# Gated cross-attention and expert layer in one launch: inverse roots in PSUM, an earlier first attend, own operands for the last pair, and all pairs' sums on VectorE

## The edit

- `wk` gets three buffers of split operands (two before) and `wk_raw` four (two before); POOL splits a `wk` chunk ahead of a left operand's chunk.
- The inverse root (`rstd_of`) works in free PSUM columns instead of in SBUF, and so does the row maximum.
- `art` is split in slot 11 instead of slot 12; `attend(0, 0)` comes after chunk 0 of slot 13 instead of after chunk 1; four of the seven output operands `bt` are loaded and split earlier.
- In the first pair the scores of pair 2 come right after `experts_in(0, 1)`, the transposes of z later, and the transpose of the second normalized sequence has bank 6.
- The last pair has operands `zs_end` of its own and more banks, and its order of products is new.
- All sums of a pair are made by DVE, some over 2 or 3 quarters in one operation; POOL makes none, and ACT no longer copies P5.

```diff
-        wk = at("wk", 80, [P, 2, 2, H2], f32r)
-        wk_raw = at("wk_raw", 96, [P, 2, H2])
+        wk = at("wk", 80, [P, 3, 2, H2], f32r)
+        wk_raw = at("wk_raw", 96, [P, 4, H2])
...
+        zs_end = at("zs_end", 128, [P, 7, 2, 2, P], f32r)
...
+        def norm_bank(p):
+            return {0: 0, 1: 7}.get(p, 4)
+        def zt_bank(p, i):
+            return {0: (2, 5), NPAIR - 1: (4, 2)}.get(p, (4, 5))[i]
+        def xt_bank(p, i):
+            return 6 if (p, i) == (1, 1) else 2 * i
-        def o_banks(m):
+        def o_banks(m, p=0):
+            if p == NPAIR - 1:
+                return {P1: 3, P2: 4, P7: 5, P6: 2, P5: 0, P4: 1, P3: 6}[m]
+            if p == NPAIR - 2:
+                return {P1: 7, P7: 5, P2: 6, P6: 0, P5: 1, P4: 6, P3: 7}[m]
             return {P1: 7, P7: 5, P2: 6, P6: 7, P5: 5, P4: 6, P3: 7}[m]
... POOL
             for n in range(12, 16):
+                split_wk(n)
                 split_left(0, P1, n - 12, q11)
-                split_wk(n)
...
-                if k == 2:
-                    split_cn(0, 1)
-                if k == 5:
-                    split_cn(0, 0)
+            split_cn(0, 1)
+            split_cn(0, 0)
...
-                    if p < NPAIR - 1:
-                        pool.wait_ge(op1_set, q + 1)
-                        tt(x_of(q, 0, 0), x_of(q, 0, 0), o_p1[:], ALU.add).then_inc(v11_set, 1)
...
-                    tt(o_e[:], o_u2[:], o_e[:], ALU.add).then_inc(ou3_set, 1)
-                    tt(x_of(q, 0, 1), x_of(q, 0, 1), o_u2[:], ALU.add).then_inc(v12_set, 1)
-                    pool.wait_ge(ou3_set, q + 1)
-                    tt(x_of(q, 1, 0), x_of(q, 1, 0), o_e[:], ALU.add).then_inc(v21_set, 1)
-                    own.done(tt(x_of(q, 1, 1), x_of(q, 1, 1), o_e[:], ALU.add))
-                    ...
-                    tt(x_of(q, 0, 1), x_of(q, 0, 1), o_y[:], ALU.add).then_inc(v12_set, 1)
-                    tt(x_of(q, 1, 1), x_of(q, 1, 1), o_y[:], ALU.add).then_inc(o22_set, 1)
... ACT
+                if s == 11:
+                    act.wait_ge(art_in, 32)
+                    act.wait_ge(c_done, 15)
+                    split_art(range(4))
                 if s == 12:
-                    act.wait_ge(art_in, 32)
-                    split_art(range(3))
...
+            for m in (P1, P7, P2, P6):
+                split_bt(m)
             square(0, 0)
...
-                    act.wait_ge(o_done, o_count(q, P5))
-                    copy(o_y[:], ps[:, o_banks(P5), :], oy_set)
... DVE
-            def take_ou2(p):
-                dve.wait_ge(o_done, o_count(p, P6))
-                ...
-                tt(o_u2[:], ps[:, o_banks(P6), :], o_p1[:], ALU.add).then_inc(ou2_set, 1)
...
+            def add_p1(q):
                 dve.wait_ge(op1_set, q + 1)
+                row = x_of(q, 0).rearrange("p (h n) -> p h n", h=2)
+                tt(row, row, o_p1[:].unsqueeze(1).to_broadcast([P, 2, H2]), ALU.add).then_inc(v11_set, 1)
+            def add_p7(q):
+                dve.wait_ge(oe_set, q + 1)
+                own.done(tt(o_e[:], o_e[:], o_p1[:], ALU.add))
+                row = x_of(q, 1).rearrange("p (h n) -> p h n", h=2)
+                tt(row, row, o_e[:].unsqueeze(1).to_broadcast([P, 2, H2]), ALU.add).then_inc(v21_set, 1)
+            def add_p6(q):
+                dve.wait_ge(o_done, o_count(q, P6))
+                ...
+                to = xs[q % 3][:].rearrange("p i (h n) -> p (i h) n", h=2)[:, 1:4, :]
+                tt(to, ps[:, o_banks(P6, q), :].unsqueeze(1).to_broadcast([P, 3, H2]), to, ALU.add)\
+                    .then_inc(ou2_set, 1)
+            def add_p5(q):
+                ...
+                to = xs[q % 3][:, :, H2:D]
+                tt(to, ps[:, o_banks(P5, q), :].unsqueeze(1).to_broadcast([P, 2, H2]), to, ALU.add)\
+                    .then_inc(o22_set, 1)
... the pair loop on DVE
                 gate_z(p, 0)
-                if p + 1 < NPAIR:
-                    if p >= 1:
-                        take_o11(p - 1)
-                    top_scores(p, 1)
-                    gate_z(p, 1)
-                    if p >= 1:
-                        take_ou2(p - 1)
-                    split_xnt(p + 1, 0)
-                    if p >= 1:
-                        take_o21(p - 1)
+                if p >= 1:
+                    add_p1(p - 1)
+                    take_o11(p - 1)
+                top_scores(p, 1)
+                gate_z(p, 1)
+                if p >= 1:
+                    add_p7(p - 1)
+                    add_p6(p - 1)
+                split_xnt(p + 1, 0)
+                if p >= 1:
+                    add_p5(p - 1)
+                    add_p4(p - 1)
... TensorE
-                    if s == 13 and k == 1:
+                    if s == 13 and k == 0:
+                        pe.wait_ge(c21_set, Q4 * NPR - 2)
+                        attend(0, 0)
                         pe.wait_ge(c21_set, Q4 * NPR)
-                        attend(0, 0)
                         attend(0, 1)
... the pair loop on TensorE, as it is after the change
+                pe.wait_ge(x1_set, 2 * (p + 1) + 1)
+                experts_in(p, 1)
+                if p == 0:
+                    pe.wait_ge(pt_lo, 2)
+                    scores(2)
+                if p >= 1:
+                    pe.wait_ge(x1_set, 2 * (p + 1) + 2)
+                    out_product(q, P7)
+                    out_product(q, P2)
+                    pe.wait_ge(op1_set, q + 1)
+                    out_product(q, P6)
+                pe.wait_ge(zg_set, 2 * p + 1)
+                transpose_xn(p + 1, 0)
+                if p >= 1:
+                    pe.wait_ge(oe_set, q + 1)
+                    out_product(q, P5)
+                    pe.wait_ge(o11_set, q + 1)
+                    out_product(q, P4)
+                if p > 0:
+                    pe.wait_ge(zg_set, 2 * p + 2)
+                transpose_xn(p + 1, 1)
+                if p >= 1:
+                    pe.wait_ge(ou2_set, q + 1)
+                    out_product(q, P3)
+                    pe.wait_ge(pt_lo, p + 2)
+                    transpose_z(p, 0)
+                    pe.wait_ge(o22_set, q + 1)
+                    transpose_z(p, 1)
```

More of the change, by code:

```diff
@@ L163, in gated_xattn_moe @@
         c_cols = little("c_cols", [P, NT])
-        rs1 = little("rs1", [P, 4, NT])
-        rs2 = little("rs2", [P, 4, 2])
-        row_max = little("row_max", [P, 2])
+        rs_work = little("rs_work", [P, 2, NT])
+        rs1 = little("rs1", [P, NT])
+        rs2 = little("rs2", [P, 2])
         neg_max = little("neg_max", [P, 2])
@@ L214, in gated_xattn_moe @@
             sem(n) for n in ("zt_done", "zr_set", "zc_raw", "zc_hi", "zc_lo"))
-        o_done, op1_set, oe_set, oy_set, ou2_set, ou3_set, v11_set, v21_set, v12_set = (
-            sem(n) for n in ("o_done", "op1_set", "oe_set", "oy_set", "ou2_set", "ou3_set", "v11_set", "v21_set",
-                             "v12_set"))
+        o_done, op1_set, oe_set, ou2_set, v11_set, v21_set = (
+            sem(n) for n in ("o_done", "op1_set", "oe_set", "ou2_set", "v11_set", "v21_set"))
         o11_set, o22_set, o21_set, o12_set = (sem(n) for n in ("o11_set", "o22_set", "o21_set", "o12_set"))
@@ L285, in load_wk @@
             def load_wk(n):
-                if n >= 2:
-                    sp.wait_ge(wk_lo, n - 1)
-                    sp.wait_ge(v_acc, n - 1)
+                if n >= 4:
+                    sp.wait_ge(wk_lo, n - 3)
+                    sp.wait_ge(v_acc, n - 3)
                 half, k = divmod(n, KD)
-                sp.dma_start(wk_raw[:, n % 2, :], wk_d[k * P:(k + 1) * P, half * H2:(half + 1) * H2])\
-                    .then_inc(wk_in[n % 2], 16)
+                sp.dma_start(wk_raw[:, n % 4, :], wk_d[k * P:(k + 1) * P, half * H2:(half + 1) * H2])\
+                    .then_inc(wk_in[n % 4], 16)
             for k in range(KD):
@@ L382, in _ @@
                         load_c(t)
-                if s in (9, 10):
-                    for t in ((11, 12, 13), (14,))[s - 9]:
+                if s == 9:
+                    for t in range(11, 15):
                         sp.wait_ge(c_done, t - 3)
@@ L402, in _ @@
                         load_cn(0, 0)
+                        load_bt(P1)
+                        load_bt(P7)
+                        sp.wait_ge(sl_done, Q4 * 12)
+                        load_bt(P2)
+                        load_bt(P6)
                     sp.wait_ge(c22_set, 4 * (pr + 1))
@@ L552, in _ @@
                    ALU.subtract).then_inc(ar_lo, 1)
-                if k == 2:
-                    split_cn(0, 1)
-                if k == 5:
-                    split_cn(0, 0)
+            split_cn(0, 1)
+            split_cn(0, 0)
             def split_bt(m):
                 pool.wait_ge(bt_hi, m + 1)
-                tt(bt[m][:, 1, :, :], bt_raw[m][:], f(bt[m][:, 0, :, :]), ALU.subtract).then_inc(bt_lo, 1)
+                for k in range(2):
```

(222 more changed lines are left out.)

146 lines of the change are left out of this document (35 added, 111 removed).

## The program it belongs to

```python
x = x + tanh(g_xattn) * attention(layernorm(x), ctx)   # Q = ln(x) Wq' + bq, K = ctx Wk' + bk
                                                       # softmax(Q K' / 32) ctx, per sequence of 128
q = layernorm(x) @ Wq_w.T; scores = q @ keys.T         # router of 64 experts
gate = softmax over the 16 best scores, 0 elsewhere
z = (layernorm(x) @ A_w.T) * gate (repeated 8 times)   # 512 columns
x = x + tanh(g_ffn) * (z @ B_w.T) * 2
```

## Where the time went without the edit

| what | before |
|---|---|
| median of 3 runs | 545.09 us |
| the profiled execution's own time | 545.35 us |
| its span in the profile | 543.3 us |
| TensorE matmul (PE) busy | 517.0 us (95%) |
| VectorE (DVE) busy | 372.6 us (69%) |
| ScalarE (ACT) busy | 275.5 us (51%) |
| GpSimd (POOL) busy | 256.2 us (47%) |
| mean granted TensorE clock | 0.98 of full speed |
| chain that ended last | PE 82%, DVE 7%, POOL 4%, ACT 3%, issue 2%, DMA 1% |

### Profiler output for the unedited kernel

One profiled execution on the slowest core, in us unless ns is written; L12 is line 12 of the kernel. 1 busy time (PEld: TensorE's weight loads), 2 busy tenths in 40 slices (PEclk: granted clock), 3 DMA queues, 4 the chain that ended last, 5 costly groups with the idle time before them and its releaser, 6 DMA issues.

```text
span 543.3 us, 7797 instructions
## 1 busy us (share of the span) xinstructions
PE 517.0 (95%) x2798; PEld 447.8 (82%) x2798; DVE 372.6 (69%) x763; ACT 275.5 (51%) x510; POOL 256.2 (47%) x202
## 2 busy tenths in 40 slices
PE   9999989999999999998896899999999999999976
PEld 8888867888888888886695798999889899988955
DVE  5786744477998679879549465674767657576295
ACT  6664567667555274344465546354454535545130
POOL 2223245374690000409285734929478392955500
PEclk9999999999999999999899799999999999999988
DMA  7879730114387799942995070551808246120122
GB/s 217 263 242 356 263 119 17 40 39 138 103 301 236 307 319 335 354 161 77 350 357 183 2 232 20 202 187 59 309 21 294 94 167 224 48 88 21 59 77 77
DMA packets 48565, 94.49 MB, mean 174 GB/s; under 512 B 2944, under 2 KB 21504, under 8 KB 48400
## 3 DMA queue, kind: packets, MB, share of 16 engines
q1 hardware_dynamic: 46800, 88.49, 47.0%
q10 hardware_dynamic: 1728, 5.52, 3.0%
HBM read 75.12 MB, written 18.87 MB: 173 GB/s over the span
## 4 chain that ended last, share of the span: by engine, by line
PE 82%; DVE 7%; POOL 4%; ACT 3%; issue 2%; DMA 1%; DVEq 0%; SPq 0%; ACTq 0%
PE ps L1417 25%; PE ps L1493 17%; PE ps L1385 14%; PE ps L1512 12%; PE ps L1454 5%; PE ps L1474 4%; PE ps L1483 3%; POOL art L498 2%; DVE xs L944 1%; PE ps L1501 1%; POOL cn L498 1%; DVE rs L944 1%; DVE xs L1141 1%; POOL wk L498 1%; DMA wq_raw<-in_wq 1%
## 5 line engine op out<-in xcount | busy, mean ns | idle before, releaser
L1417 PE MATMUL ps<-ring,lhs 128*128 128x512 f32 x672 | 153.8, 390 | 0.0
L1417 PEld LDWEIGHTS ps<-ring,lhs 128*128 128x128 f32 x672 | 126.0, 188 | 26.6 <-issue 0.5
L1493 PE MATMUL ps<-art,xnt 128*128 128x288 f32 x768 | 108.6, 298 | 0.6 <-DVE xs L1141 0.5
L1493 PEld LDWEIGHTS ps<-art,xnt 128*128 128x128 f32 x768 | 103.5, 189 | 2.2 <-DVE xs L1141 1.8
L1385 PE MATMUL ps<-wq,wk 128*128 128x512 f32 x384 | 88.4, 390 | 4.0 <-POOL wk L498 3.6
L1385 PEld LDWEIGHTS ps<-wq,wk 128*128 128x128 f32 x384 | 71.7, 188 | 20.4 <-ACT wk L623 3.1
L1512 PE MATMUL ps<-bt,zs 128*128 128x512 f32 x336 | 84.8, 403 | 1.2 <-DVE xs L944 0.7
L1512 PEld LDWEIGHTS ps<-bt,zs 128*128 128x128 f32 x336 | 63.4, 193 | 14.4 <-DVE xs L944 1.1
L498 POOL TENSOR_TENSOR cn<-cn_raw,cn 128x512 fp32r<-128x512 f32 x32 | 42.0, 1334 | 44.0 <-ACT cn L623 44.0
L944 DVE TENSOR_TENSOR ring<-bq,ring 128x512 fp32r<-128x512 f32 x40 | 43.3, 1108 | 17.0 <-ACT ring L623 17.0
L498 POOL TENSOR_TENSOR lhs<-lraw,lhs 128x512 fp32r<-128x512 f32 x24 | 38.8, 1648 | 25.5 <-ACT lhs L623 13.3
(11 more groups left out here) (150 smaller groups left out, 769.8 us busy)
## 6 DMA issues: line engine op xcount, KB each, us to landing
bq<-in_ctx_t SPq DMA_DIRECT2D x8, 1024.0 KB, 8.0
g_scratch<-a SPq DMA_DIRECT2D x8, 1024.0 KB, 5.7
xt<-in_x_t SPq DMA_DIRECT2D x8, 1024.0 KB, 7.1
gb<-g_scratch SPq DMA_DIRECT2D x8, 1024.0 KB, 9.7
xs<-in_x SPq DMA_DIRECT2D x16, 512.0 KB, 4.3
cn_raw<-in_ctx SPq DMA_DIRECT2D x16, 512.0 KB, 8.4
out_x<-xs SPq DMA_DIRECT2D x32, 256.0 KB, 2.1
xbuf<-in_x ACTq DMA_DIRECT2D x10, 512.0 KB, 4.5
```

Of the source, the lines that this page charges most:

```text
L1417: last = nc.tensor.matmul(ps[:, s % 2 * 4 + b, :], lhs[m][:, a, k, b * P:(b + 1) * P], ring[:, k, c, :], start=(k == 0 and q == 0), stop=( ...
L1493: last = nc.tensor.matmul(ps[:, 2 * i + h, 0:ZC], xnt[i][:, a, k, :], art[:, c, k, h, :], start=(n < 2), stop=(n >= 46))
```

## Timing with the edit

The kernel now needs 2.3% more time.

The changed kernel took 557.46 us (median of 4 runs, 557.31 to 557.82) beside 545.02 us for the kernel before: 1.0227 times as long, 95% interval 1.0209 to 1.0245. It is 12.4 us slower.

A forecast was written before the change was run, and what follows sets the result against it. The prediction took TensorE, busy for 95% of the span, to bound the kernel, so only its waits and order count. It summed 545.1 - 18 + 16 to 543 us and predicted 543.0 us, range 536.5 to 551.0.

The forecast's parts named there:

- The gains: All stretches outside the pair loop: fewer waits of TensorE and faster matmuls give back 18 us in all.
- the weight stage: PE waits 3.6 us for POOL's `wk` splits; more `wk` buffers should give back about 3.5 us.
- the earlier attend: PE waits 3.1 us for `cn`; the earlier `art` split and attend should give back about 3 us.
- the first pair: The 7.4 us wait for gated z: inverse root loses its stalls, scores fill the hole; about 7.5 us goes.
- the end: Last products: full matmul rate saves 2.6 us, own operands shrink waits, DVE's sums afterwards grow; about 4 us gained in all.
- the forecast wait of about 2 us for the second normalized sequence: In the first pair, a new wait of about 2 us comes in, set against the gain there.
- The mechanism of the loss: Pair loop: DVE's chain restarts behind its P2 add; P7's sums and P6's wide add delay P3; 16 us lost.
- P3 waits about 1.9: In each of six pairs P6's bank comes free near 498.4 instead of 494.52, so P3 waits about 1.9 us.
- 2.6 a pair, six times: 16 lost: Pair loop: P3's wait of about 1.9 us plus 0.7 at the second transpose of z, in each of six pairs.
- The fall of the clock: Strongest way to slower (slower 0.32): each new wait lowers the granted clock, half of 2.6 us in six pairs, 551 us.
- The sum: Whole kernel: 545.1 less 18 of gains plus 16 of loss in the pair loop makes 543 us.

## Looking back

### Why the prediction was wrong

The main cause of the measured 12.4 us: in six pairs TensorE waits, 22.2 us in all, until DVE has added P6 and so freed the PSUM bank that P3, the last of a pair's seven products, needs. That add now stands behind two more operations on DVE, and in five of these pairs POOL's splits of `cn` (the context operand of the attention two pairs ahead) make those operations longer. With the waits and a lower clock behind five of them the six pairs grew by 34.7 us, while the rest of the kernel became 22.7 us shorter. With the old sums, made by POOL and DVE together, put back and all else of the change kept, the kernel took 527.09 us, less than the 545.35 us of the kernel before.

- **The gains** were forecast as 3.5 us for the weight stage, 3 for the earlier attend, 7.5 for the first pair and 4 for the end: 18. The traces show 4.6, 4.4, 8.8 and 4.9, 22.7 in all. Each stretch became shorter where it was said to, and each by a little more; they are read from the traces, and no run tested them one by one. In the first pair the forecast wait of about 2 us for the second normalized sequence came as 1.9.
- **The mechanism of the loss** was right as far as it went; POOL's part in it was missing. The prediction said that DVE's chain restarts behind its add of P2 in every pair, that P7's sums and the wide add of P6 would hold P3, and that this would recur six times. With the same operations in another order, P6 ahead of P7, P3's wait fell from 4.1 to 0.55 us and the time to 534.53 us (one run).
- **The step that failed is the size of that term: "P3 waits about 1.9", "2.6 a pair, six times: 16 lost".** It measured 34.7 us. The forecast read DVE's chain in one pair of the kernel before, the last of the six, and took it six times. In that pair POOL does not split `cn`; in the other five it does, beside DVE. The small operation that scales the gates shows this in the kernel before already (timelines of DVE and PE there):

```profile
332.94 1.28 DVE L1180 TENSOR_SCALAR gate<-gate,gate_sum 128x64 f32<-128x64 f32 x1
334.86 0.68 DVE L944 TENSOR_TENSOR o_u<-ps,o_p 128x512 f32<-128x512 f32 x1
335.86 1.64 PE L1512 MATMUL ps<-bt,zs 128*128 128x512 f32 x6
...
493.48 0.26 DVE L1180 TENSOR_SCALAR gate<-gate,gate_sum 128x64 f32<-128x64 f32 x1
...
496.34 1.63 PE L1512 MATMUL ps<-bt,zs 128*128 128x512 f32 x6
```

It took 1.28 us in five pairs and 0.26 in the one that was read. So in those five P6's bank was free 0.3 us before P3 began (335.54 and 335.86) and not 1.1 as there (495.20 and 496.34). In the changed kernel POOL, relieved of its sums, does its second `cn` split of a pair in that stretch as well: 16.4 us after the start of P1, where it was 23.7 before. Beside the splits P7's two sums, whose operands lie in SBUF alone, took 1.10 us instead of 0.68 and 2.27 instead of 1.23; with the 1.0 us of the small operation that is 2.5 us, and P3 waited 4.1 us instead of 1.7.

The forecast's durations came from operations that read PSUM, and the add of P6, which reads it too, took 1.76 us in both kinds of pair. The Trainium skill, in "SBUF — State Buffer", section "Who interferes with whom", says that a DVE instruction with two SBUF inputs contends with a GpSimd instruction that reads SBUF, and one with at most one SBUF input outside the two-port modes does not; on the sums the trace agrees, with 1.23 to 2.27 beside 1.76 and 1.76. Why the small operation, which scales one tile by a number for each row, grows as well was not tested.

With POOL's splits held back until DVE's adds were done, the waits were 1.6 us and the six pairs took 15.6 us more than before, where the forecast had 16. That this agrees so well is partly luck: the waits for P3 and for the second transpose of z were 1.6 and 0.23 us, not 1.9 and 0.7, and 1.1 us of wait at the last pair's experts and 3.0 us more of busy time on TensorE made up for it. The other 19.1 us are what the overlap with POOL costs, the clock included.

- **The fall of the clock** stood in the prediction as the strongest way to slower, with 551 us. It came, in those five pairs only: after a wait of 4.1 us the granted clock was 0.50 to 0.64 in the next 4.1 us, after one of 1.7 us it was 1.00. With useless matmuls in the hole it stayed at 1.00, the six pairs took 207.3 us instead of 213.8 and the kernel 550.46 us, so the clock is worth about 6.5 of the 19 us; the rest is the longer wait (5 times 4.1 less 1.6 is 12.5 us).
- **The sum** then misses on one term: 545.0 - 22.7 + 34.7 is 557, which lies outside the range of 536.5 to 551; 18 and 16 had given 543.

What stays open: 2.7 us by which the six pairs are longer than before with the old sums put back, of which 2.1 are a new wait of the last pair's experts for DVE's split; behind it the clock was 0.58 for 4.1 us, and the 96 matmuls of the experts took 14.57 us, where the changed kernel has 13.05. The kernels show a likely cause, which no run tested. Before, TensorE waited at that place for the split of the pair's first sequence alone (`xnt_lo` at 4p + 2), and began at 498.60, ahead of the second sequence's split at 499.76. The changed kernel waits for both (`xnt_lo` at 4p + 4), and with the old sums put back the experts began at 484.02, right behind a second split that ran from 482.69 to 483.97.

### What to carry to other kernels

Count what stands on an engine's queue between the operation that it waits for and the one that frees a buffer; that chain can grow though the busy time hardly does. With POOL's splits held back DVE was busy for 375.6 us, beside 372.6 before, and the six pairs still took 15.6 us more. Put the operation that frees a PSUM bank first and the sums that nobody waits for behind it. When work is taken from one engine, ask what that engine then does earlier, and beside whom. And read a duration in more than one round of a loop before it is multiplied: here the last round was the odd one.

### What the runs showed of the hardware that had not been expected

What POOL did earlier was DVE's loss: a one-line wait on POOL, with no work removed, took the changed kernel from 557.46 to 538.05 us. Beside POOL's splits three of DVE's operations without a PSUM operand grew by 0.4 to 1.0 us each, the one of 64 columns (0.26 to 1.28) as much as the one of 1024 (1.23 to 2.27), while POOL's two-piece split took 2.5 us with DVE's sums out of its way (4.97 for two of them) and up to 3.5 beside them. A hole of 2.1 us, with the old sums put back, was followed by a clock of 0.58 in the next 4.1 us, as one of 4.1 us was, while the clock stayed at 1.00 after holes of 1.6 to 1.7 us. And work of no use in the holes of 4.1 us made the kernel 7.0 us faster, by the clock alone.
